# Pair table rows of 3200 cells, zeroed in 2560-byte pieces, and feature transfers split into 112 and 13 partitions

## The edit

A table row gets 3200 cells, of which 3125 are used, so that it is 25,600 bytes; it is zeroed in 10 pieces of 2560 bytes where it was 25 pieces of 1000 bytes. The keys of the edges, the view for loading and the zero strip follow the new row length. The three transfers of the features between device memory and the 125 partitions of `X` become two each, of partitions 0 to 111 and 112 to 124, and the waits for them count both.

```diff
--- before.py
+++ after.py
@@ -29,10 +29,11 @@
 EA = 4
 ECC = EC // EA
 ZQ = 4
-ZR = 25
+ZR = 10
 MG = 4
 NMG = EC // MG
-TRASH = ROWS * N
+ROW = 3200
+TRASH = ROWS * ROW
 HALF = [(0, 13), (13, 12)]
 COLS = [nj * Q for j0, nj in HALF]
 CHUNKS = [[(0, 4 * Q), (4 * Q, 4 * Q), (8 * Q, 4 * Q), (12 * Q, Q)], [(0, 4 * Q), (4 * Q, 4 * Q), (8 * Q, 4 * Q)]]
@@ -113,7 +114,7 @@
         uv_d = [nc.dram_tensor(f"uv{s}_d", (HEADS + 1, 2, COLS[s]), F32, kind="Internal").ap() for s in range(2)]
         wide_d = nc.dram_tensor("wide_d", (128, CT, N), F32, kind="Internal").ap()
         x_d = nc.dram_tensor("x_d", (Q, NB * D), F32, kind="Internal").ap()
-        pair_rows = pairs[0:TRASH, :].rearrange("(i p c) t -> i p c t", p=128, c=N)
+        pair_rows = pairs[0:TRASH, :].rearrange("(i p c) t -> i p c t", p=128, c=ROW)
 
 
         X = sb("X", [128, NB, D])
@@ -355,6 +356,7 @@
         ev0 = [sum(EVS[i % 2] for i in range(k)) for k in range(STEPS + 3)]
 
         LAND = 4
+        PART = [(0, 112), (112, Q)]
         ZREG = 64
         ORDER = [MG - 1, 1, 2, 0]
 
@@ -376,12 +378,13 @@
             sp.dma_start(wgt_c, edge_weight.rearrange("(c k) -> c k", k=CW)).then_inc(S("wgt_in"), 16)
 
 
-            sp.dma_start(X[0:Q, :, :], x.rearrange("(j p) f -> p j f", p=Q)).then_inc(S("x_in"), 16)
+            for p0, p1 in PART:
+                sp.dma_start(X[p0:p1, :, :], x.rearrange("(j p) f -> p j f", p=Q)[p0:p1]).then_inc(S("x_in"), 16)
             sp.dma_start(idx_i[:, 0:1], root_idx[0:1].partition_broadcast(128)).then_inc(S("idx_in"), 16)
             sp.dma_start(small[:, 0:1], eps0.partition_broadcast(128)).then_inc(S("idx_in"), 16)
             sp.wait_ge(S("zero_made"), 1)
-            flat = pairs[0:TRASH, :].rearrange("(i p r c) t -> i p r (c t)", p=128, r=ZR, c=N // ZR)
-            zero = R[:, 0:2 * N // ZR].unsqueeze(1).to_broadcast([128, ZR, 2 * N // ZR])
+            flat = pairs[0:TRASH, :].rearrange("(i p r c) t -> i p r (c t)", p=128, r=ZR, c=ROW // ZR)
+            zero = R[:, 0:2 * ROW // ZR].unsqueeze(1).to_broadcast([128, ZR, 2 * ROW // ZR])
             sp.dma_start(pairs[TRASH:TRASH + 2 * SC * 128, :].rearrange("(p c) t -> p (c t)", p=128),
                          R[:, 0:4 * SC]).then_inc(S("zero_tail"), 16)
             for i in range(NB + ZQ):
@@ -488,7 +491,8 @@
             for r in range(LCR):
                 lc_load(r, r % NB, r // NB)
             sp.wait_ge(S("ln_done"), 4 * NB)
-            sp.dma_start(x_d[:, :], Xf[0:Q, :]).then_inc(S("x_out"), 16)
+            for p0, p1 in PART:
+                sp.dma_start(x_d[p0:p1, :], Xf[p0:p1, :]).then_inc(S("x_out"), 16)
             for r in range(LCR, 2 * NB):
                 sp.wait_ge(S("l3_max"), r - LCR + 1)
                 lc_load(r, r % NB, r // NB)
@@ -525,7 +529,8 @@
                     sp.wait_ge(S("ring_pe"), base["z3"] + 4 * (c - 1))
                 slot = R[:, WSLOT[c]:WSLOT[c] + CT * nn].rearrange("p (t n) -> p t n", t=CT)
                 sp.dma_start(slot, wide_d[:, :, n0:n0 + nn]).then_inc(S(WSEM[c]), 16)
-            sp.dma_start(Xf[0:Q, :], x_d[:, :]).then_inc(S("x_back"), 16)
+            for p0, p1 in PART:
+                sp.dma_start(Xf[p0:p1, :], x_d[p0:p1, :]).then_inc(S("x_back"), 16)
             sp.wait_ge(S("hmax"), 2 * NB)
             sp.wait_ge(S("ring_pe"), base["z3"] + NB)
             for r in range(LCR):
@@ -1265,7 +1270,7 @@
             tt, ts, stt, cp = v_.tensor_tensor, v_.tensor_scalar, v_.scalar_tensor_tensor, v_.tensor_copy
             link = Chain(dve, S("dve_chain"))
 
-            v_.memset(R[:, 0:2 * N // ZR], 0.0).then_inc(S("zero_made"), 1)
+            v_.memset(R[:, 0:2 * ROW // ZR], 0.0).then_inc(S("zero_made"), 1)
             link.mark(v_.memset(val, 0.0))
             link.mark(v_.memset(keyd, 0.0))
             link.mark(v_.memset(small[:, 1:2], 0.5))
@@ -1294,7 +1299,7 @@
             link(stt(e1, e2, 128.0 - Q, e1, ALU.mult, ALU.add))
             dve.wait_ge(S("src_in"), 16)
             link(cp(e2, src_i))
-            stt(key_c, e1, float(N), e2, ALU.mult, ALU.add).then_inc(S("key_made"), 1)
+            stt(key_c, e1, float(ROW), e2, ALU.mult, ALU.add).then_inc(S("key_made"), 1)
 
             dve.wait_ge(S("needT"), 1)
             ts(bneed[0:1, :], ps[0:1, 7, 0:ECC], 1.0, None, ALU.add).then_inc(S("need_made"), 1)
@@ -1400,7 +1405,7 @@
                     link(v_.tensor_reduce(out=rneedf[0:1, :], in_=rsel[0:1, :, :], axis=AX_X, op=ALU.max))
                     ts(rneed[0:1, :], rneedf[0:1, :], 1.0, None, ALU.max).then_inc(S("rneed_made"), 1)
                 if t == 3:
-                    dve.wait_ge(S("x_in"), 16)
+                    dve.wait_ge(S("x_in"), 32)
                 if 3 <= t < 3 + NB:
                     stats_of(t - 3)
                 if t == 3 + NB:
@@ -1783,7 +1788,7 @@
                     tt(d, d, t, ALU.add).then_inc(S("l3_den"), 1)
                 else:
                     if q == 0:
-                        dve.wait_ge(S("x_out"), 16)
+                        dve.wait_ge(S("x_out"), 32)
                     p = k - 2 if k % 2 else k - 4
                     if p >= 0:
                         dve.wait_ge(S("aux_full"), aux0[p] + len(CHUNKS[p % 2]))
@@ -1902,7 +1907,7 @@
             def outs_in(q):
                 k, j = divmod(q, NB)
                 if k == STEPS and j == 8:
-                    dve.wait_ge(S("x_back"), 16)
+                    dve.wait_ge(S("x_back"), 32)
                     link(tt(X[0:Q, :, :], X[0:Q, :, :], bcs[0:Q, 4, :].unsqueeze(1).to_broadcast([Q, NB, D]), ALU.add))
                 if k == STEPS + 1:
                     out_in(STEPS, j - 2 - LATER)
```

## The program it belongs to

```python
edge_index = jnp.stack([src, dst])
deg = jnp.maximum(jax.ops.segment_sum(jnp.ones(dst.shape, jnp.float32), dst, num_segments=3125), 1.0)
...
h = jnp.maximum(_layernorm(x, axis=-1), 0.0)
# layer 0 (L0): scatter-add of x[src] by dst, eps, two dense layers with batch norm
x = x + _L0_gnn_ref(h, src, dst, edge_weight, ...)
h = jnp.maximum(_layernorm(x, axis=-1), 0.0)
# layer 1 (L1): two weighted aggregations, w * h[src] summed by dst
x = x + _L1_gnn_ref(h, edge_weight, ..., edge_index, batch0, L1_gnn_root_idx)
h = jnp.maximum(_layernorm(x, axis=-1), 0.0)
# layer 2 (L2): unweighted aggregation, scaled by deg ** -0.5
x = x + _L2_gnn_ref(h, deg_isqrt[:, None], L2_gnn_W, L2_gnn_b, src, dst)
h = jnp.maximum(_layernorm(x, axis=-1), 0.0)
# layer 3 (L3): two attention convolutions, softmax over the edges of each dst
x = x + _L3_gnn_ref(h, edge_index, ...)
```

## The kernel as it stood

| what | before |
|---|---|
| median of 3 runs | 3927.73 us |
| profiled execution, its own time | 3929.54 us |
| its span | 3927.8 us |
| busy: PE, DVE, ACT, POOL | 86%, 60%, 21%, 17% |
| mean granted TensorE clock | 0.952 |
| DMA packets, and those under 2 KB | 311732, 232727 |
| DMA bytes, mean rate | 523.96 MB, 133 GB/s |
| `pairs<-R` (zeroing), 25 issues | 3125.0 KB each, 39.6 us median to landing |
| `pairs<-w` (indirect add), POOL busy | 620.4 us, 1551 ns each, x400 |

### One profiled run, no edit

The page is one execution under the profiler, slowest core; times in us unless marked ns, Lnnn a source line. Parts: engine busy times, 40 slices in busy tenths (PEclk is TensorE's granted clock), DMA queues, the critical chain, the costliest instruction groups (busy, mean ns, idle before and its releaser), DMA issues. The chain is left out here.

```text
span 3927.8 us, 33666 instructions
## 1 busy us (share of the span) xinstructions
PE 3392.4 (86%) x12468; PEld 1923.1 (49%) x12468; DVE 2366.9 (60%) x3072; ACT 835.3 (21%) x1097; POOL 650.5 (17%) x463
## 2 busy tenths in 40 slices
PE   6960799887999999899835999999999999965998
PEld 6850677664455554445422444444444444453444
DVE  9960233234211111334379988998998899856997
ACT  0100233234100000133201222222222223241232
POOL 1688888850000000000000000000000000010000
PEclk9999999998999999899957999999999999987999
DMA  9999999993343344221154222222222232275222
GB/s 206 221 218 212 279 312 312 261 250 108 112 134 127 130 134 140 71 63 59 58 163 137 66 72 80 72 79 64 91 85 72 83 95 72 79 249 168 68 65 68
DMA packets 311732, 523.96 MB, mean 133 GB/s; under 512 B 91521, under 2 KB 232727, under 8 KB 310039
## 3 DMA queue, kind: packets, MB, share of 16 engines
q1 hardware_dynamic: 197489, 441.37, 38.2%
q10 hardware_dynamic: 52480, 60.01, 4.8%
q0 software_dynamic: 61600, 20.44, 4.5%
HBM read 361.99 MB, written 159.75 MB: 133 GB/s over the span
## 5 line engine op out<-in xcount | busy, mean ns | idle before, releaser
L1005 PE MATMUL ps<-R,B 125*128 125x500 f32 x2800 | 1095.3, 542 | 20.4 <-DVE R L1817 13.0
L1005 PEld LDWEIGHTS ps<-R,B 125*128 125x128 f32 x2800 | 503.9, 190 | 591.8 <-issue 544.7
L609 POOL DMA_INDIRECT pairs<-w x400 | 620.4, 1551 | 228.7 <-issue 99.3
L850 PE MATMUL ps<-R,H 125*128 125x500 f32 (+1 forms) x1400 | 554.3, 553 | 35.0 <-DVE R L1590 21.7
L1203 ACT ACTIVATE R<-R,asc 125x1625 f32<-125x1625 f32 (+1 forms) x200 | 320.2, 1601 | 1079.5 <-DVE R L1804 1079.5
L620 POOL DMA_DIRECT2D B<-ct_d x50 | 27.1, 545 | 2703.0 <-PE ps L1005 2566.2
L733 PE MATMUL ps<-R,H 125*128 125x375 f32 (+1 forms) x1000 | 304.8, 452 | 167.6 <-DMA R<-pairs 167.6
L1817 DVE SCALAR_TENSOR_TENSOR R<-R 125x1625 f32<-125x1625 f32 (+1 forms) x250 | 445.1, 1780 | 0.0
L1804 DVE SCALAR_TENSOR_TENSOR R<-H,asc 125x1625 f32<-125x1625 f32 (+1 forms) x200 | 369.0, 1846 | 114.8 <-PE ps L1012 87.3
L850 PEld LDWEIGHTS ps<-R,H 125*128 125x128 f32 x1400 | 258.9, 195 | 316.3 <-issue 313.6
L1679 DVE SCALAR_TENSOR_TENSOR Fb<-R,asc,Fb 125x1625 f32<-125x1625 uint16 (+1 forms) x192 | 353.9, 1843 | 5.5 <-DVE Fb L1679 0.5
(11 more groups left out here) (281 smaller groups left out, 2804.6 us busy)
## 6 DMA issues: line engine op xcount, KB each, us to landing
pairs<-R SPq DMA_DIRECT2D x25, 3125.0 KB, 39.6
R<-ct_d SPq DMA_DIRECT2D x175, 406.2 KB, 3.2
R<-ct_d SPq DMA_DIRECT2D x175, 375.0 KB, 3.0
R<-pairs SPq DMA_DIRECT2D x25, 2500.0 KB, 11.1
R<-wt_d SPq DMA_DIRECT2D x50, 812.5 KB, 4.3
R<-wt_d SPq DMA_DIRECT2D x50, 750.0 KB, 4.1
wt_d<-R ACTq DMA_DIRECT2D x13, 1250.0 KB, 8.3
wt_d<-B ACTq DMA_DIRECT2D x12, 1250.0 KB, 7.8
```

Source lines behind the costliest of these rows:

```text
L609: pool.indirect_dma_start(pairs, bass.IndirectOffsetOnAxis(ap=key_u[:, c:c + 1], axis=0), val[:, c, :], None, compute_op=ALU.add)\
L850: last = mm(ps[:, bank, at:at + w], rows[0:Q, j, f * 128:(f + 1) * 128], TL[q % TS][0:Q, o:o + w], start=j == 0 and at == 0, stop=j == NB ...
L1005: last = mm(ps[:, bank, at:at + w], rows[0:Q, j, f * 128:(f + 1) * 128], TT[q % TR][0:Q, o:o + w], start=j == 0 and at == 0, stop=j == NB ...
```

## Forecast, written ahead of the run

The prediction took GpSimd's scatter of edges into the pair table to set the time where the change acts. Its terms, 25 - 10 + 5 = 20 us plus perhaps 5, gave 3903 us, range 3882 to 3918.

## On the chip

Change in run time: -1.3%.

The changed kernel takes 3879.21 us, median of 6 runs (3877.56 to 3883.83), against 3930.04 us for the kernel before in the same comparison: 50.8 us less, ratio 0.9874 with a 95% interval of 0.9862 to 0.9887. The prediction was 3903 us, 27 us less; its range ended at 3882.

What follows compares the result with a forecast made beforehand.

Steps and rivals of the forecast that it cites:

- The chain: Scatter of 50,000 edges into the pair table: 400 indirect adds on GpSimd, one per 1.86 us, set the time there.
- an earlier end of the zeroing: TensorE restarts sooner than 407 us but catches up with the scatter by about 700 us: no gain by itself.
- The start: GpSimd's scatter: first zeroed block reported at about 38 to 42 us, near the first merge, so adds start 25 us earlier.
- the pace of zeroing: Pair table zeroing: 309 GB/s instead of 221, so 82 MB take about 265 us instead of 347.
- the small adds behind larger packets: Scatter rounds two to six: larger zeroing packets ahead of the adds may lengthen each landing wait 2 us, 10 us lost.
- shorter contention: An extra gain of perhaps 5 us, added to the 20 us sum of the other terms.
- The reload: Late in the kernel: split feature store and reload may free a few ct_d loads, 5 us gained.

## Review

### Why the direction was right and the size was not

**What set the time.** The main cause of the 51 us is that the scatter of the edges into the pair table, 400 indirect adds on GpSimd, starts earlier and then waits less for its adds to land: its first add moved from 65.67 to 38.48 us and its last from 851.45 to 816.93 us, and the start of the layers behind it moved by 33 to 34 us. The rest is the feature reload before the second attention convolution, which no longer holds up other loads: the stretch after it fell from 74.2 to 63.1 us. With one part of the change at a time the gains were 25.7 us for rows and zeroing pieces, 13.5 us for the first feature load and 10.9 us for the later store and reload. Their sum is 50.1 us, which agrees with the 50.8 us of the whole change; each part is known to some 4 to 7 us.

**The chain was named rightly.** The prediction said that the adds bound this stretch and that an earlier end of the zeroing brings nothing by itself. TensorE's aggregation was at work by 270 us instead of 407 us, but only waited more: SyncE, which loads the finished blocks for it, waited 182.2 us in all for finished rounds of adds, and before the change 46.9 us. The view of waits (who waited for what: us in total, times, longest) shows it, first before, then after.

```profile
SPq L401 <- POOLq L605: 46.9, 3, 30.5
...
SPq L404 <- POOLq L610: 182.2, 5, 63.4
```

**The start, 25 us predicted, 27.2 us measured.** Two things made it. The feature load of 125 partitions kept the DMA engines 0.35 busy (121 GB/s) and blocked SyncE's next issue for 24.52 us; in two parts they were 0.93 busy from 2 to 10 us (255 GB/s) and zeroing began 16 us earlier. The Trainium skill, "DMA: Bandwidth & Descriptors", in its section on why a DMA increments its semaphore by 16, says that a transfer uses the largest number of engines up to 16 that divides its slowest dimension. That makes 5 for 125 partitions, 16 for 112, 13 for 13. The trace agrees: 5 of 16 is 0.31, against 0.35 measured with the small loads beside it. The second thing is that SyncE can report a landed block only when it is not held in an issue. In the kernel before, the first block landed 18.7 us after its issue, at 46.6 us, and was reported when SyncE began the fifth zeroing issue, at 64.82 us; the first add followed 0.85 us later.

```profile
64.82 14.09 SPq L392 DMA_DIRECT2D pairs<-R  x1
```

That last distance is 0.85 us in every kernel run here but two. In those two, the changed kernel and the one with 5000-byte pieces, the fifth issue begins by 35 us and the first add comes at 38.5 us, 2 to 3 us after the first merge (the joining of duplicate edges on VectorE) at 35.9 and 36.5 us. That floor is why the parts do not quite add: 11.5 us by the load alone and 17.7 us by the rows alone, 29.2 us, against 27.2 us together. The prediction had this mechanism and nearly its size; the pace of zeroing, which it took at 309 GB/s, was 363.

**The step that failed: the small adds behind larger packets, 10 us back predicted, 7.3 us gained measured.** A round of adds waits for earlier ones to land, and the first five such waits are long while zeroing runs. The prediction held that 2560-byte packets ahead of the adds would lengthen each of them by 2 us. They became shorter, 7.0 to 8.4 us instead of 7.6 to 8.8 us (37.0 us in all instead of 41.3), and the time from first to last add fell from 785.8 to 778.5 us. Even with the 5 us that the prediction allowed for shorter contention, this term was 5 us lost where 7.3 us were gained: 12 us of the 24 us by which the sum missed, the largest share. The packet was taken as the thing an add queues behind; what the runs show is that at nearly equal packet size the waits fall as the pace of zeroing rises. From first to last add it took 785.8 to 788.5 us in the three kernels with pieces of 1000 bytes (about 225 GB/s), 780.4 us with 1008 bytes (276 GB/s) and 773.4 us with aligned 1024 bytes (325 GB/s). Larger pieces cost something: 778.5 and 780.6 us with 2560 bytes, 5 to 7 us more than with 1024 bytes, although zeroing was faster still (367 GB/s). So the feared effect seems to exist, and was outweighed. With 5000 bytes it was 782.3 us, too near the spread of 2 to 3 us between kernels that zero alike to add to this.

**The reload, 5 us predicted, 11 us measured.** The mechanism was right and its size was taken by half. In the stretch behind the 125-partition reload, VectorE waited 18.8 us in four waits for loads of the counts (`ct_d`), over which it runs with `max`; with only the later store and reload split it waited 9.0 us once, and the stretch fell by 10.9 us. The row with 18.8 us was there to be read. This is 6 us of the 24 by which the sum missed; the start is 2. The store, split too, gave nothing.

**Why larger aligned pieces zero faster.** The prediction put it down to size. Size is enough, but it is not the only way: from 100 to 140 us, 1000-byte pieces moved 225 GB/s, 1008-byte ones 276, 1024-byte ones that start at multiples of 1024 bytes 325, aligned 2560-byte ones 367, and unaligned 5000-byte ones 389. By these rates, which hold all traffic of the stretch, and 16 engines, a piece took 71, 58, 50, 112 and 206 ns of an engine. The two aligned ones give, as an estimate, 10 ns a piece and 40 ns per 1000 bytes. An unaligned piece of 1000 bytes took 22 ns more than that, but an unaligned one of 5000 bytes nothing more (206 against 209 ns), so the extra time is not a fixed charge on every unaligned piece; what it is stays open. With 25 pieces to a row as before, padded from 1000 to 1024 bytes, and the split transfers of the change, the kernel took 3881.4 us, which cannot be told from the 3879.2 us of the full change. So in this kernel an aligned start, with 2.4% more bytes, brings nearly all that the larger pieces bring. The Trainium skill, "DMA: Bandwidth & Descriptors", section "How a descriptor splits into AXI transactions", says that a read that starts off a 256-byte boundary fetches unused bytes. Here the strip that is read is the same short one for every piece, and the odd addresses are on the written side, of which that section says nothing; the direction agrees for 1000 and 1008 bytes, not for 5000, and no run here tells which boundary a write wants.

**What stays open.** The profiled execution of the changed kernel ran 6.5 us above its median, and 7 us of the 51 are not in its trace. From the last add to the feature store it took 1109.5 us, where the three kernels that differ from it only in the zeroing took 1103.4 to 1104.7 us, so some 5 of the 7 us may lie there. Why an execution is slower in that stretch, no run shows.

### What to carry to other kernels

Look first at a transfer that leaves most DMA engines idle, like the one of 125 partitions: at 0.35 busy it cost not only its own time but that of the sequencer behind it and of the loads issued after it, and two transfers of 112 and 13 partitions mended it. For a large fill in pieces of about a kilobyte, pad the row so that each piece starts aligned, or make the pieces several times longer. With the split transfers in place, aligned pieces of 1024 bytes gained 48 us and unaligned ones of 5000 bytes 41 us, where the full change gained 51. A loop that both issues and reports landings reports late whenever an issue blocks; price that hold, not the landing.

### What the runs showed that was not expected

In three profiled executions (the one with only the later store and reload split, and those with pieces of 1008 and 1024 bytes) TensorE was granted 0.50 of its clock, the lower level of 1.2 GHz, from 36 to 200 us, where the others had 1.00. What decides it is not shown: from 25 to 36 us, before it fell, TensorE ran 58 matmuls in the kernel before too, whose clock stayed. It cost nothing there: in the windows from 100 to 140 us VectorE was busy 39.45 us of 40 in the kernel with 1024-byte pieces and in the kernel before alike, and TensorE finished 244 and 245 matmuls. TensorE's work in that stretch is bounded by VectorE's merge. The timed runs agree: of 19 executions of the kernel before, the 8 with a mean granted clock near 0.905 have a median of 3928.1 us, the 11 near 0.953 one of 3929.6 us.
